# Heat-kernel residual and layernorm on 8 cores: x in four pieces, transposed rows of blocks 6, 7 and the last given by load

## The chip, the cores and the metric

The kernel runs on the 8 cores of one Trainium2 chip. Each core computes 512 of the 4096 output rows, on its own; no core reads what another wrote. The metric is the device time in microseconds (us) of the slowest core. Before the change the median of 3 runs is 243.47 us (243.1 to 245.44).

## The reference

```python
t_eff = jnp.clip(t[0], 1e-08, None)
x_spec = jnp.einsum('nk,nc->kc', adj, x)              # adj 4096x4096, x 4096x128
coefs = jnp.exp(-evals * t_eff)[:, None]
out = jnp.einsum('nk,kc->nc', adj, coefs * x_spec)
return _layernorm(x + out, axis=-1)
```

All is float32. The first product needs all of `adj` (64 MiB), the second only the core's own 512 rows of it, but transposed, with k on the partitions.

## The kernel before

Every core computes all of `x_spec`, so that nothing has to be exchanged, and reads all of `adj` for that. It walks over `adj` by blocks of columns: block 0 is 256 columns wide, blocks 1 to 7 are 512, and the last, block 8, is 256. A block comes as loads of 1 MiB (128 partitions by 2048 floats): loads 0 to 3 are block 0, then 8 loads for each of blocks 1 to 7 (load 36 begins block 5, 44 block 6, 52 block 7), and loads 60 to 63 are block 8. SyncE (SP) issues them in the order of `ARRIVALS` into a ring of 10 slots of 1 MiB, `raw`; before it fills a slot again it waits until what lay there has been used. A load is worked on as two chunks of 1024 columns (four smaller ones for the last load).

Precision comes from splitting: ScalarE (ACT) rounds each chunk to `a_hi` (L356), VectorE (DVE) makes `a_lo` = chunk minus `a_hi` (L431), and TensorE (PE) adds three products for each column tile into `y_ps`: x_hi with a_hi (L511), x_lo with a_hi (L512), x_hi with a_lo (L515). There are 7 buffers for split chunks, so ACT can be at most 7 chunks ahead of PE.

When a block is through, ACT copies `y_ps` to `y_sb` (L373), PE transposes it (`turn_y`, L546), DVE scales it by the exponentials (L448), ACT and DVE split it (`s_hi`, `s_lo`, L380 and L455), and PE does the second product, three matmuls for each 128 rows of k (L553, L554, L557), into `o_ps`. `turn_y(b)` stands after the sixth chunk of block b+1, and the second products of block b after that block's chunks 11 to 14; `turn_y(7)` stands after the fourth chunk of block 8.

The second product needs the own rows transposed, `at_hi` and `at_lo`. They come in one of two ways. For most blocks PE transposes them out of the block's own load (the fifth load of blocks 1 to 7, load 40 for block 5): `turn`, L536, four 128x128 transposes for each of the 4 tiles, one tile after each of the four chunks behind the own load. They go to PSUM, and ACT and DVE evict them (L366, L436). For the blocks in `GIVEN` the host has already transposed them, and a further load of 1 MiB, `adj_turned` (L316), brings them right behind the own load; ACT and DVE then read them from the ring, and SP waits at L308 for the last of these evictions before it reuses the slot. For a block that PE transposes, SP waits at L314 until its own load has been transposed.

x (2 MiB) comes in pieces between the first loads of `adj`, into the ring's slots 8 and 9, which `adj` first needs at its loads 8 and 9; ACT and DVE split it in 8 groups (L348, L425).

At the end come `turn_y(8)`, the last second products, four transposes of `o_ps` (L585), the layernorm of the 512 rows, and two stores.

```python
OWN_AT = [0] + [4] * 7 + [0]
GIVEN = [5, 6, 7]
...
X_PIECES = [(0, 4), (4, 16), (16, 32)]
X_AHEAD_OF = [(0, 0), (0, LOAD // 2), (2, 0)]
```

Of the kernel before, what the change touches and what calls it, by code (L numbers as in the profile page):

```python
# [25 lines left out]
P = 128  # L26
# [28 lines left out]
OWN_AT = [0] + [4] * 7 + [0]  # L55


GIVEN = [5, 6, 7]


ARRIVALS = []
for _b in range(BLOCKS):
    for _load in range(FIRST_LOAD[_b], FIRST_LOAD[_b + 1]):
        ARRIVALS.append(("adj", _load))
        if _b in GIVEN and _load == FIRST_LOAD[_b] + OWN_AT[_b]:
            ARRIVALS.append(("turned", _b))


# [2 lines left out]
    _size = LOAD // 2 if _load == 0 else LOAD // 4 if _load == LOADS - 1 else LOAD  # L71
    PIECE_TABLE += [(_load, _start, _size) for _start in range(0, LOAD, _size)]

X_PIECES = [(0, 4), (4, 16), (16, 32)]
X_AHEAD_OF = [(0, 0), (0, LOAD // 2), (2, 0)]


CHUNK = 1024
# [35 lines left out]
    return (group_of_load(load) * (LOAD // WIDTHS[0]) + start // WIDTHS[0]) // XT  # L114


def begins_x(c):
    return c < FIRST_CHUNK[1] and (c == 0 or x_group(c) != x_group(c - 1))


def turned_through(kt):
# [4 lines left out]
def plan():  # L126

    beside = {name: {} for name in ("turn", "evict", "copy_y", "turn_y", "scale", "high", "low", "second")}

    def add(name, c, what):  # L130
        beside[name].setdefault(c, []).append(what)

    for b in range(BLOCKS):
        after, tiles = FIRST_CHUNK[b + 1], WIDTHS[b] // P
        own = CHUNKS_THROUGH[own_load(b)]
        for j in range(tiles):
            if b not in GIVEN:
                add("turn", own + j, FIRST_KT[b] + j)
            add("evict", own + j + 3, FIRST_KT[b] + j)
        if b == LAST:  # L140
            continue

        copy, turn, scale, second = (-1, 3, 1, 7) if b == 0 else (2, 3, 5, 8) if b == LAST - 1 else (0, 5, 4, 11)
        add("copy_y", after + copy, b)
        add("turn_y", after + turn, b)
        add("scale", after + scale, b)
        add("high", after + scale + 1, b)
        add("low", after + scale + 1, b)
        for j in range(tiles):
            if b < LAST - 1 or j < 1:  # L150
                add("second", after + second + j, FIRST_KT[b] + j)
    return beside


def heat_layernorm(nc, x, adj, adj_turned, evals, t, out):
    beside = plan()

    with ExitStack() as ctx:
# [139 lines left out]
        @block.sync  # L298
        def _(sp):
            for at, (kind, number) in enumerate(ARRIVALS):  # L300
                if RAW - X_SLOTS <= at < RAW:

                    sp.wait_ge(x_lo_ready, (at - (RAW - X_SLOTS) + 1) * XG // X_SLOTS)
                if at >= RAW:
                    gone, left = ARRIVALS[at - RAW]
                    if gone == "turned":

                        sp.wait_ge(at_lo_ready, FIRST_KT[left + 1])  # L308
                    else:

                        sp.wait_ge(a_lo_ready, CHUNKS_THROUGH[left])
                        b = block_of_load(left)
                        if left == own_load(b) and b not in GIVEN:
                            sp.wait_ge(turned, turned_through(FIRST_KT[b + 1] - 1))  # L314
                if kind == "turned":
                    sp.dma_start(raw[:, at % RAW], adj_turned[GIVEN.index(number)]).then_inc(whole_loaded(kind, number)[0], 16)  # L316
                    continue
                for load, start, size in PIECE_TABLE:
                    if load != number:
                        continue  # L320
                    if (load, start) in X_AHEAD_OF:
                        k = X_AHEAD_OF.index((load, start))
                        first, end = X_PIECES[k]
                        sp.dma_start(x_raw(first, end), piece(x, first * C, end * C)).then_inc(x_loaded[k], 16)  # L324
                    sp.dma_start(raw[:, at % RAW, start:start + size], piece(adj[load], start, start + size)  # L325
                                 ).then_inc(loaded(load, start)[0], 16)

            sp.wait_ge(rows_ready_dve, OT // 2)
            sp.dma_start(out[:, OT // 2:], out_sb[:, OT // 2:]).then_inc(out_stored, 16)
            sp.wait_ge(out_stored, 32)  # L330
# [9 lines left out]
        def _(act):  # L340
# [41 lines left out]
            for c in range(-AHEAD, CHUNKS):  # L382
                h = c + AHEAD
                if h < CHUNKS:
                    if begins_x(h):
                        split_x_high(x_group(h))
                    if h == CHUNKS_THROUGH[1]:

                        act.wait_ge(t_ready, 1)
                        act.activation(coef[:], evals_sb[:], ACT.Exp, scale=neg_t[:]).then_inc(coef_ready, 1)  # L390

                        act.wait_ge(eps_ready, 1)
                        act.activation(std[:, :1], eps_sb[:], ACT.Sqrt).then_inc(root_tried, 1)
                    split_high(h)
# [23 lines left out]
        def _(dve):  # L418
# [39 lines left out]
            for c in range(-AHEAD, CHUNKS):  # L458
                h = c + AHEAD
                if h < CHUNKS:  # L460
                    if begins_x(h):
                        split_x_low(x_group(h))
                    if h == CHUNKS_THROUGH[0]:
                        dve.wait_ge(spectrum_loaded, 32)
                        dve.tensor_scalar(neg_t[:], t_sb[:], T_MIN, -1.0, ALU.max, ALU.mult).then_inc(t_ready, 1)
                    split_low(h)
# [164 lines left out]
```

## Time and profile before

| | |
|---|---|
| median of 3 runs | 243.47 us (243.1 to 245.44) |
| the profiled execution: its time | 244.68 us |
| its span on the slowest core, core 4 | 243.1 us |
| spans of all cores | 240.0 to 243.1 us |
| busy on core 4: PE, DVE, ACT | 226.9, 187.3, 162.8 us |
| read from HBM on a core | 72.37 MB |
| chain that ended last: PE, DMA | 51%, 33% |

The profile is one execution. Its time is 1.58 us more than the span of its slowest core, since something lies around the span, and 1.21 us more than the median. Stretches are given in us from the start of the span. Busy shares near 100% on PE and on the DMA engines at once are the thing to untangle here: which of the two is waited for changes from one part of the program to the next.

### The profile page before, as it was taken

The numbers are of one execution on the slowest core, as the hardware profiler recorded it, in microseconds if no ns is written. First come the engines' busy times: TensorE is split into PE (matmuls) and PEld (weight loads), VectorE is DVE, ScalarE is ACT, GpSimd is POOL, SyncE is SP. The second block draws the span as 40 slices with busy tenths as digits, with TensorE's granted clock in tenths as the row PEclk, the third lists the DMA queues.
The fourth block names the chain that finished last, engine by engine and source line by source line (L and its number), as shares of the span: only waits on it lengthen the run. The fifth ranks groups of instructions, "written<-read, shape, count | busy, mean of one in ns | idle before, by whom it ended". The sixth has DMA issues, their size and how long they took to land.

```text
span 243.1 us, 3806 instructions; the slowest of 8 cores (240.0 to 243.1 us)
## 1 busy us (share of the span) xinstructions
PE 226.9 (93%) x1104; PEld 185.7 (76%) x1104; DVE 187.3 (77%) x205; ACT 162.8 (67%) x200; POOL 0.7 (0%) x6
## 2 busy tenths in 40 slices
PE   4689999999999999999999999999999995999991
PEld 2678977788778888888888888888868874789960
DVE  1375997869997899699688868699577994699714
ACT  3558776759775886688577856597457874589212
POOL 1000000000000000000000000000000000000000
PEclk9999999999999999999999999999999999799998
DMA  5999999999999999999999999998999999992001
GB/s 147 321 305 353 325 338 348 333 340 338 345 346 329 345 329 326 359 337 350 328 344 321 360 341 340 345 344 313 319 326 337 346 321 284 337 324 99 3 0 44
DMA packets 11251, 72.87 MB, mean 300 GB/s; under 512 B 1504, under 2 KB 1760, under 8 KB 2784
## 3 DMA queue, kind: packets, MB, share of 16 engines
q1 hardware_dynamic: 10800, 72.49, 88.9%
q8 instruction: 10, 0.16, 0.3%
q10 hardware_dynamic: 432, 0.15, 0.2%
q14 instruction: 9, 0.07, 0.1%
HBM read 72.37 MB, written 0.26 MB: 299 GB/s over the span
## 4 chain that ended last, share of the span: by engine, by line
PE 51%; DMA 33%; DVE 4%; SPq 4%; ACT 4%; issue 3%; DVEq 0%; ACTq 0%
DMA raw<-adj 33%; PE y_ps L515 14%; PE y_ps L512 13%; PE y_ps L511 13%; PE turn_ps L536 3%; SPq L325 3%; DVE a_lo L431 3%; ACT a_hi L356 3%; PE o_ps L553 2%; PE o_ps L557 2%; PE o_ps L554 2%; DVE at_lo L436 1%; PE yt_ps L546 1%; ACT at_hi L366 1%; SPq L324 1%
## 5 line engine op out<-in xcount | busy, mean ns | idle before, releaser
L431 DVE TENSOR_TENSOR a_lo<-raw,a_hi 128x1024 fp32r<-128x1024 f32 (+1 forms) x131 | 152.5, 1196 | 37.2 <-ACT a_hi L356 36.5
L356 ACT ACTIVATE a_hi<-raw 128x1024 fp32r<-128x1024 f32 (+1 forms) x131 | 130.3, 1033 | 51.8 <-DMA raw<-adj 47.0
L511 PE MATMUL y_ps<-a_hi,x_hi 128*128 128x512 f32 (+1 forms) x288 | 106.8, 377 | 7.4 <-ACT a_hi L356 7.3
L512 PE MATMUL y_ps<-a_hi,x_lo 128*128 128x512 f32 (+1 forms) x288 | 104.7, 370 | 0.0
L515 PE MATMUL y_ps<-a_lo,x_hi 128*128 128x512 f32 (+1 forms) x288 | 82.1, 374 | 1.1 <-DVE a_lo L431 0.7
L511 PEld LDWEIGHTS y_ps<-a_hi,x_hi 128*128 128x128 f32 x288 | 55.2, 192 | 18.7 <-issue 10.0
L512 PEld LDWEIGHTS y_ps<-a_hi,x_lo 128*128 128x128 f32 x288 | 55.3, 192 | 8.7
L515 PEld LDWEIGHTS y_ps<-a_lo,x_hi 128*128 128x128 f32 x288 | 50.8, 191 | 14.2 <-issue 6.1
L380 ACT ACTIVATE s_hi<-s_sb 128x512 fp32r<-128x512 f32 (+1 forms) x9 | 5.2, 583 | 12.9 <-DVE s_sb L448 12.9
L553 PE MATMUL o_ps<-at_hi,s_hi 128*128 128x512 f32 x32 | 13.7, 428 | 0.0
L436 DVE TENSOR_TENSOR at_lo<-turn_ps,at_hi 128x512 fp32r<-128x512 f32 x20 | 13.6, 682 | 0.0
L554 PE MATMUL o_ps<-at_lo,s_hi 128*128 128x512 f32 x32 | 12.6, 394 | 0.0
L557 PE MATMUL o_ps<-at_hi,s_lo 128*128 128x512 f32 x32 | 12.2, 392 | 0.0
L536 PE MATMUL turn_ps<-ident,raw 128*128 128x128 f32 x80 | 12.0, 272 | 0.0
L366 ACT ACTIVATE at_hi<-turn_ps 128x512 fp32r<-128x512 f32 x20 | 11.6, 582 | 0.2 <-PE turn_ps L536 0.2
L536 PEld LDWEIGHTS turn_ps<-ident,raw 128*128 128x128 f32 x80 | 9.8, 140 | 2.2
L448 DVE TENSOR_TENSOR s_sb<-yt_ps,coef 128x512 f32<-128x512 f32 (+1 forms) x9 | 5.6, 626 | 6.8 <-PE yt_ps L546 6.8
L425 DVE TENSOR_TENSOR x_lo<-raw,x_hi 128x512 fp32r<-128x512 f32 x8 | 5.5, 685 | 4.3 <-ACT x_hi L348 4.3
L436 DVE TENSOR_TENSOR at_lo<-raw,at_hi 128x512 fp32r<-128x512 f32 x12 | 8.2, 685 | 0.0
L373 ACT ACTIVATE y_sb<-y_ps 128x512 f32<-128x512 f32 (+1 forms) x9 | 4.9, 540 | 4.6 <-PE y_ps L515 4.6
L366 ACT ACTIVATE at_hi<-raw 128x512 fp32r<-128x512 f32 x12 | 7.4, 614 | 0.0
L553 PEld LDWEIGHTS o_ps<-at_hi,s_hi 128*128 128x128 f32 x32 | 6.2, 193 | 1.3 <-issue 0.4
(38 smaller groups left out, 58.7 us busy)
## 6 DMA issues: line engine op xcount, KB each, us to landing
raw<-adj SPq DMA_DIRECT2D x62, 1024.0 KB, 22.9
raw<-adj_turned SPq DMA_DIRECT2D x3, 1024.0 KB, 26.7
raw<-adj SPq DMA_DIRECT2D x2, 512.0 KB, 7.0
raw<-x SPq DMA_DIRECT2D x1, 1024.0 KB, 13.7
raw<-adj SPq DMA_DIRECT2D x4, 256.0 KB, 21.5
raw<-x SPq DMA_DIRECT2D x1, 768.0 KB, 7.5
raw<-x SPq DMA_DIRECT2D x1, 256.0 KB, 3.2
out<-y_sb ACTq DMA_DIRECT2D x1, 128.0 KB, 1.8
```

What stands on the lines that cost most here:

```text
L325: sp.dma_start(raw[:, at % RAW, start:start + size], piece(adj[load], start, start + size)).then_inc(loaded(load, start)[0], 16)
L356: act.activation(split_chunk(a_hi, c), raw_chunk(c), ACT.Copy).then_inc(a_hi_ready, 1)
L366: act.activation(at_hi[:, kt % TURNED], turned_tile(kt), ACT.Copy).then_inc(at_hi_ready, 1)
L431: dve.tensor_tensor(split_chunk(a_lo, c), raw_chunk(c), split_chunk(a_hi, c).bitcast(F32), ALU.subtract).then_inc(a_lo_ready, 1)
L436: dve.tensor_tensor(at_lo[:, kt % TURNED], turned_tile(kt), at_hi[:, kt % TURNED].bitcast(F32), ALU.subtract).then_inc(at_lo_ready, 1)
L511: pe.matmul(y, x_hi[:, n], hi[:, columns], start=c == FIRST_CHUNK[b] and i == 0, stop=False)
L512: pe.matmul(y, x_lo[:, n], hi[:, columns], start=False, stop=False)
L515: last = pe.matmul(y, x_hi[:, n], lo[:, columns], start=False, stop=c == FIRST_CHUNK[b + 1] - 1 and i == len(tiles) - 1)
L536: last = pe.transpose(turn_ps[:, kt % OT, u * P:(u + 1) * P], raw[:, place("adj", own_load(b)), start:start + P], ident[:])
L553: pe.matmul(o_ps[:], spectrum(s_hi, kt), at_hi[:, kt % TURNED], start=False, stop=False)
L554: pe.matmul(o_ps[:], spectrum(s_hi, kt), at_lo[:, kt % TURNED], start=False, stop=False)
L557: pe.matmul(o_ps[:], spectrum(s_lo, kt), at_hi[:, kt % TURNED], start=False, stop=kt == KT - 1).then_inc(second_done, 1)
```

## The change

`GIVEN` becomes [6, 7, LAST]: block 5's rows are transposed by PE again, and those of block 8 are loaded. The load of block 8's rows is the last one of the ring, behind load 63, and only as wide as it has data: 1024 of 2048 columns, 0.5 MiB, for its 2 tiles. Its evictions stand at chunk CHUNKS-4 and CHUNKS-3, behind the split of the last chunk. x's third piece of 1 MiB becomes two of 0.5 MiB, one ahead of load 2 and one ahead of load 3, and ACT and DVE split both groups of x that a load needs ahead of that load's first chunk.

```diff
-GIVEN = [5, 6, 7]
+GIVEN = [6, 7, LAST]
...
-        if _b in GIVEN and _load == FIRST_LOAD[_b] + OWN_AT[_b]:
+        if _b in GIVEN and _load == (LOADS - 1 if _b == LAST else FIRST_LOAD[_b] + OWN_AT[_b]):
             ARRIVALS.append(("turned", _b))
...
-X_PIECES = [(0, 4), (4, 16), (16, 32)]
-X_AHEAD_OF = [(0, 0), (0, LOAD // 2), (2, 0)]
+X_PIECES = [(0, 4), (4, 16), (16, 24), (24, 32)]
+X_AHEAD_OF = [(0, 0), (0, LOAD // 2), (2, 0), (3, 0)]
...
-def begins_x(c):
-    return c < FIRST_CHUNK[1] and (c == 0 or x_group(c) != x_group(c - 1))
+
+X_SPLIT_AT = {0: [0], 2: [1]}
+for _load in range(1, FIRST_LOAD[1]):
+    X_SPLIT_AT[CHUNKS_THROUGH[_load - 1]] = [2 * _load, 2 * _load + 1]
...
-            add("evict", own + j + 3, FIRST_KT[b] + j)
+            add("evict", CHUNKS - AHEAD + j if b == LAST else own + j + 3, FIRST_KT[b] + j)
...
-                    sp.dma_start(raw[:, at % RAW], adj_turned[GIVEN.index(number)]).then_inc(whole_loaded(kind, number)[0], 16)
+                    width = OWN * WIDTHS[number] // P
+                    sp.dma_start(raw[:, at % RAW, :width], adj_turned[GIVEN.index(number)][:, :width]).then_inc(whole_loaded(kind, number)[0], 16)
...
-                    if begins_x(h):
-                        split_x_high(x_group(h))
+                    for g in X_SPLIT_AT.get(h, []):
+                        split_x_high(g)
```

DVE's loop has the same edit with `split_x_low`. The changed file's line numbers are 2 or 3 higher from there on, so L511 of before is L514 after, and L536 is L539.

On PE, around the second of block 5's four transposed tiles, this is the order before (y_ps is the first product, o_ps the second):

```order
L515 MATMUL y_ps<-a_lo,x_hi 128x512 x2
L511 MATMUL y_ps<-a_hi,x_hi 128x512
L512 MATMUL y_ps<-a_hi,x_lo 128x512
L511 MATMUL y_ps<-a_hi,x_hi 128x512
L512 MATMUL y_ps<-a_hi,x_lo 128x512
L515 MATMUL y_ps<-a_lo,x_hi 128x512 x2
L553 MATMUL o_ps<-at_hi,s_hi 128x512
L554 MATMUL o_ps<-at_lo,s_hi 128x512
L557 MATMUL o_ps<-at_hi,s_lo 128x512
```

The same place after the change:

```order
L518 MATMUL y_ps<-a_lo,x_hi 128x512 x2
L539 MATMUL turn_ps<-ident,raw 128x128 x4
L514 MATMUL y_ps<-a_hi,x_hi 128x512
L515 MATMUL y_ps<-a_hi,x_lo 128x512
L514 MATMUL y_ps<-a_hi,x_hi 128x512
L515 MATMUL y_ps<-a_hi,x_lo 128x512
L518 MATMUL y_ps<-a_lo,x_hi 128x512 x2
L539 MATMUL turn_ps<-ident,raw 128x128 x4
L556 MATMUL o_ps<-at_hi,s_hi 128x512
L557 MATMUL o_ps<-at_lo,s_hi 128x512
L560 MATMUL o_ps<-at_hi,s_lo 128x512
```

A group of four transposes has come in behind each of four chunks (two of them are seen here); in block 8 two such groups have gone.

On ACT, the end of the split of the last load and what follows it, before (last_loaded are the semaphores of the last load's four pieces):

```order
L356 ACTIVATE a_hi<-raw 128x512 [waits last_loaded3,chunk_done]
L366 ACTIVATE at_hi<-turn_ps 128x512 [waits turned,second_done] x2
L380 ACTIVATE s_hi<-s_sb 128x512 [waits s_scaled,second_done]
L373 ACTIVATE y_sb<-y_ps 128x256 [waits chunk_done,y_transposed]
L380 ACTIVATE s_hi<-s_sb 128x256 [waits s_scaled,second_done]
```

And after the change:

```order
L359 ACTIVATE a_hi<-raw 128x512 [waits last_loaded3,chunk_done]
L369 ACTIVATE at_hi<-raw 128x512 [waits raw_loaded6,second_done]
L383 ACTIVATE s_hi<-s_sb 128x512 [waits s_scaled,second_done]
L369 ACTIVATE at_hi<-raw 128x512 [waits raw_loaded6,second_done]
L376 ACTIVATE y_sb<-y_ps 128x256 [waits chunk_done,y_transposed]
L383 ACTIVATE s_hi<-s_sb 128x256 [waits s_scaled,second_done]
```

The first eviction of block 8's rows now waits for a load (raw_loaded6, the ring's last) and stands ahead of `s_hi` of block 7; the second stands behind it.

## Rows read from the trace of the kernel before

**Rows 1.** Span and mean granted PE clock by core.

```profile
core 4: 243.1 us, clock 0.990
...
core 6: 241.7 us, clock 0.993
```

**Rows 2.** The page's 40 slices of core 4, each 6.08 us.

```profile
PEclk9999999999999999999999999999999999799998
...
GB/s 147 321 305 353 325 338 348 333 340 338 345 346 329 345 329 326 359 337 350 328 344 321 360 341 340 345 344 313 319 326 337 346 321 284 337 324 99 3 0 44
```

**Rows 3.** Chain that ended last, core 4: start, duration, what.

```profile
39.57 0.70 PE y_ps L515 x2
...
132.92 0.45 PE turn_ps L536 x4
...
195.19 9.20 DMA raw<-adj
```

**Rows 4.** Timeline of PE, `turn_y` (L546), core 4: start, duration, instruction, [idle before].

```profile
118.63 0.60 PE L546 MATMUL yt_ps<-ident,y_sb 128*128 128x128 f32 x4
...
145.48 0.60 PE L546 MATMUL yt_ps<-ident,y_sb 128*128 128x128 f32 x4
...
170.43 0.60 PE L546 MATMUL yt_ps<-ident,y_sb 128*128 128x128 f32 x4
...
197.15 0.60 PE L546 MATMUL yt_ps<-ident,y_sb 128*128 128x128 f32 x4
...
225.33 0.60 PE L546 MATMUL yt_ps<-ident,y_sb 128*128 128x128 f32 x4
```

**Rows 5.** The same on core 6.

```profile
146.55 0.60 PE L546 MATMUL yt_ps<-ident,y_sb 128*128 128x128 f32 x4
...
171.49 0.60 PE L546 MATMUL yt_ps<-ident,y_sb 128*128 128x128 f32 x4
...
196.47 0.60 PE L546 MATMUL yt_ps<-ident,y_sb 128*128 128x128 f32 x4
...
223.51 0.63 PE L546 MATMUL yt_ps<-ident,y_sb 128*128 128x128 f32 x4 [0.75 <-ACT y_sb L373]
```

**Rows 6.** Timeline of PE around 205 us, core 4: load 57's first chunk.

```profile
205.72 0.47 PE L511 MATMUL y_ps<-a_hi,x_hi 128*128 128x512 f32 x1 [2.50 <-ACT a_hi L356]
...
207.05 0.86 PE L515 MATMUL y_ps<-a_lo,x_hi 128*128 128x512 f32 x2 [0.18 <-DVE a_lo L431]
```

**Rows 7.** The same on core 6.

```profile
204.59 0.47 PE L511 MATMUL y_ps<-a_hi,x_hi 128*128 128x512 f32 x1 [2.02 <-ACT a_hi L356]
...
205.92 0.70 PE L515 MATMUL y_ps<-a_lo,x_hi 128*128 128x512 f32 x2 [0.16 <-DVE a_lo L431]
```

**Rows 8.** Core 4 by stretch: length, busy PE PEld DVE ACT POOL, PEclk, DMA share, GB/s.

```profile
46.00:142.00 96.00, 95.85 (x458) 78.70 (x457) 83.24 (x83) 71.36 (x84) 0.00 (x0) 1.00 1.00 340
...
205.00:215.00 10.00, 9.10 (x32) 7.13 (x33) 7.20 (x7) 6.83 (x8) 0.00 (x0) 0.83 1.00 337
```

**Rows 9.** Timeline of SP, core 4: start and length of runs of DMA issues.

```profile
133.45 9.73 SPq L325 DMA_DIRECT2D raw<-adj  x8
148.22 0.33 SPq L316 DMA_DIRECT2D raw<-adj_turned  x1
166.37 5.14 SPq L325 DMA_DIRECT2D raw<-adj  x8
```

**Rows 10.** The page's costliest groups, the transposes: busy, mean ns of one, idle.

```profile
L536 PE MATMUL turn_ps<-ident,raw 128*128 128x128 f32 x80 | 12.0, 272 | 0.0
```

**Rows 11.** Timeline of ACT, core 4, early: start, duration, instruction, [idle before].

```profile
37.03 1.06 ACT L356 ACTIVATE a_hi<-raw 128x1024 fp32r<-128x1024 f32 x1 [1.31 <-DMA raw<-adj]
```

**Rows 12.** Timelines of ACT and PE, core 6, the end.

```profile
216.79 1.06 ACT L356 ACTIVATE a_hi<-raw 128x1024 fp32r<-128x1024 f32 x1 [1.70 <-DMA raw<-adj]
...
222.68 0.57 ACT L373 ACTIVATE y_sb<-y_ps 128x512 f32<-128x512 f32 x1
...
229.03 0.47 PE L553 MATMUL o_ps<-at_hi,s_hi 128*128 128x512 f32 x1
```

More of the change, by code:

```diff
@@ L460, in _ @@
                 if h < CHUNKS:
-                    if begins_x(h):
-                        split_x_low(x_group(h))
+                    for g in X_SPLIT_AT.get(h, []):
+                        split_x_low(g)
                     if h == CHUNKS_THROUGH[0]:
```

## The prediction

> **What bounds the kernel now.** I read the spans first, then the slices, then the chain, and last the timeline of PE by its marks. The slowest core is 4, with 243.1 us; core 6 has 241.7 [rows 1]. In the slices the loads run at about 340 GB/s nearly to the end, and PE's granted clock is full but for one place, the slice at about 207 us [rows 2]. Two things that both look busy need a view that says who waits for whom, and that is the chain. It is PE alone from 39.57 to 132.92 us; later it goes through a load issued at 195.19 that took 9.20 us to land, at 204.39 [rows 3]. So the kernel is bound by PE in its long middle, by the arrival of one load at 204, and by PE again to the end.
>
> The balance can be computed. A block that PE transposes takes 145.48 - 118.63 = 26.85 us from one `turn_y` to the next; block 5, whose rows are loaded, takes 170.43 - 145.48 = 24.95 us [rows 4]. A load of 1 MiB (1.049 MB) at 340 GB/s takes 3.08 us [rows 8], so 8 loads take 24.7 us, and 27.7 us where a load of turned rows is added. In the transposing blocks PE falls behind the loads by about 2.2 us a block and so builds up work that waits for it. In the three blocks with given rows the loads are slower than PE by 2.8 us a block and eat that stock. It lasts for block 5 and block 6 and is gone in block 7: PE stands idle 2.50 us for load 57's first chunk and 0.18 us for its low part [rows 6]. Behind that the clock was granted at 0.83 over 205 to 215 us [rows 8], the lower of its two levels (1.2 and 2.4 GHz) for a part of it: 10 x 0.17 = 1.7 us of PE's time lost. On core 6 the idle times are 2.02 and 0.16 us [rows 7], with 0.75 us more at `turn_y(7)` [rows 5].
>
> **The change, part by part.** Block 5 gets 16 transposes. The difference of the two block lengths above, 26.85 - 24.95 = 1.90 us, is their price with all that hangs on them, on PE, which is busy there without a gap. It lies on the path that sets the end.
>
> Block 5's 1 MiB load goes. Every load from 41 on comes one transfer earlier, 3.08 us. Load 57 landed at 204.39 and PE began it at 205.72, 1.33 us later [rows 3, 6]; now it lands at about 201.3 and could begin at 202.6.
>
> When does PE want it? From `turn_y(6)` on core 4 at 197.15 to the end of load 56 it worked until 205.72 - 2.50 = 203.22, so 6.0 us [rows 4, 6]. After the change `turn_y(5)` is at 145.48 + 26.85 = 172.33, `turn_y(6)` 24.95 later at 197.28, and load 57 is wanted at 203.3. It is there 0.7 us before. On core 6 the same sum is 146.55 + 26.85 + 24.95 = 198.35 [rows 5], wanted at 204.4 and there at about 201.5 (204.59 - 3.08), 2.9 us of room. So the wait at 205 goes, and the clock's fall with it: 4.4 us on core 4 (2.50 + 0.18 + 1.7).
>
> Block 8 loses 8 transposes. Four of them take 0.45 us in the chain [rows 3], so 0.9 us of PE is saved, again where PE has no gap.
>
> The sum for core 4: `turn_y(6)` to `turn_y(7)` was 225.33 - 197.15 = 28.18 us; less 2.50, 0.18, 1.7 and 0.9 it is 22.9. For core 6: 223.51 - 196.47 = 27.04, less 2.02, 0.16, 0.75 and 0.9, is 23.2. I take 23.1. From `turn_y(7)` to the end of the span core 4 takes 243.1 - 225.33 = 17.8 us. Core 4: 197.28 + 23.1 + 17.8 = 238.2. Core 6: 198.35 + 23.1 + 17.8 = 239.2. Core 6, whose `turn_y(4)` is the latest of the eight, becomes the slowest, and the gain on the chip's time is 243.1 - 239.2 = 3.9 us, not the 4.9 us of core 4. With the 1.58 us around the span this execution would give 240.8; the median of the runs shown is 1.21 us under the profiled one, so the forecast is 243.47 - 3.9 = 239.6 us.
>
> The load of turned rows for block 8 is 0.5 MiB, 1.5 us, behind load 63. The loads end in the slice from 218.8 to 224.9, at about 222 [rows 2]; now load 63 ends 3.1 us before that and the turned rows 1.6 us before, at about 220.5. ACT comes to them when it has split load 63. What waits behind that eviction is `s_hi` of block 7, and for it PE's second product at L553, 5.5 us behind `turn_y(7)` (229.03 against 223.51) [rows 5, 12]. On core 4 that is 220.4 + 5.5 = 225.9, and the eviction and `s_hi` take some 1.2 us together: they would have to begin by 224.7, 4 us after the landing. Cost nothing; its cover is PE's chunks of loads 62 and 63; if it were gone, each us late is a us. Bounds: 0 to 1.5.
>
> The next wait in line is `turn_y(7)` itself. On core 6 ACT was bound from load 61's landing (216.79) over its four evictions to the copy of y that ends at 223.25 [rows 12], 6.5 us. 3.08 us earlier is 220.2, and PE comes at 198.35 + 23.1 = 221.4. On core 4 the same gives 220.2 against 220.4, so there it may bind by some tenths, which core 6 hides.
>
> x in four pieces brings load 2 forward by 1.5 us and no later load. PE gains about a us in block 0, but at 37.03 ACT waits for a load again and splits it as soon as it lands [rows 11], and the chain is PE's only from 39.57 [rows 3]. The lead is lost in that wait: 0, at most 0.5 on the cores that wait least there, and 0.5 us the other way if the extra issue holds the first loads up.
>
> **A rule weighed.** The mean of one transpose in the groups is 272 ns [rows 10], but four in a row take 0.45 us in the chain, 0.11 each, since matmuls overlap. The sum goes by the latter and by the block lengths. The Trainium skill, "TensorE: Matmul & The Clock Gate", Part 4 (PE-mode transpose), gives about 275 ns for a 128x128 transpose in a kernel, most of it access latency. That agrees with the mean row; taken as throughput it would make block 5's sixteen cost 4.4 us and the eight removed give back 2.2, so 2.2 net where the rows say 1.0, and the gain 2.7 us.
>
> **Rivals.** (a) The load stream does not come forward by a whole transfer. The ring makes this possible: SP issued nothing from 148.5 to 166.37 [rows 9] because it waited for the evictions of block 5's turned rows, and the load issued at 195.19, behind block 6's, landed in 9.20 us, so with the ring almost empty. That wait stays for block 6. If load 57 comes only 1 us earlier, core 4 can begin it at 204.7 and wants it at 203.3: 1.4 us of idle time stay, and with the clock's fall 3.1, so it ends at 241.3 and the time is 241.7; if it comes no earlier at all, only the 0.9 us of block 8 are left, 242.6. So 240 to 242.6 us. For it: that wait is seen. Against: it too moves forward, since it hangs on load 54's landing. (b) Transposes cost 272 ns each [rows 10]: 243.47 - 2.7 = 240.8 us. The block lengths speak against it. (c) The tail binds: the turned rows or ACT's and DVE's last work hold `s_hi` up by 0.5 to 1.5 us: 240.1 to 241.1. (d) x gives something after all: 1 us, 238.6. (e) Slower than before: SP's wait for PE's transposes of load 40 (L314) empties the ring. In block 4 these ended at 132.92 + 0.45 [rows 3], 14.7 us behind `turn_y(3)`, and SP went on at 133.45 [rows 9]; in block 5 it is 145.48 + 14.7 = 160.2. The load issued then stands ten transfers ahead of the one that landed at 204.39, so the stream brings it at 204.39 - 10 x 3.08 = 173.6, and 9.2 us is what a load needs with the ring nearly empty: it decides from 164.4 on. Up to 4 us beyond, the transfer gained covers it; at 7 us beyond, load 57 lands 3.9 us later than it did, and the time is 243.47 + 3.9 - 0.9 = 246.5. Blocks 1 to 4 have this very wait and show 340 GB/s throughout [rows 8], and there are 4 us of room here.
>
> **How the numbers follow.** The forecast, PE without a gap from block 2 to the end, gets 0.58 and its own range is 238.5 to 240.7. (a) gets 0.15, (b) 0.04, (c) 0.11, (d) 0.07, (e) 0.05. Other runs of before lie 0.4 us under and 2.0 us over the median, and 1% is 2.4 us, about what a measurement here can tell from no change: faster means under 241.0 us. Forecast, (b), (c) and (d) lie there, 0.80, less 0.02 for their upper ends: 0.78. (a) is mostly within 1%, and with those 0.02 that makes 0.17. Slower is (e): 0.05. The range 238.2 to 242.2 holds the forecast, (b), (c), (d) in most and most of (a).
>
> **What would show it.** In the changed profile: `turn_y(4)` to `turn_y(5)` is 26.9 us, not 24.95; PE has no wait of over 0.3 us for ACT between 60 and 215 us, and the granted clock stays full there; `turn_y(7)` on core 4 stands near 220.4; from it to the end 17.8 us; the core whose `turn_y(4)` is latest is slowest; the turned rows land before 222. The prediction is wrong if PE still waits at load 57, if SP's issue behind load 40's transposes comes later than 164.4, or if `s_hi` of block 7 waits for the last load.

## The result, and the profile after

| | before | after |
|---|---|---|
| median of 5 runs | 243.47 us | 241.42 us |
| lowest to highest | 243.1 to 245.44 | 240.14 to 241.81 |
| profiled execution | 244.68 us | 241.5 us |
| its slowest core | core 4, 243.1 us | core 3, 239.9 us |

After over before is 0.9867, with an interval of 0.9828 to 0.9907: the kernel is 1.3% faster. In microseconds five runs leave the size loose: the medians lie 2.05 us apart (0.8%), the means 2.9, and 1.3% of 243.47 is 3.2. The forecast was 239.6 us, a gain of 3.9 and a ratio of 0.984. The sign held, and so did the full range of 238.2 to 242.2. The largest chance, 0.78, was on a time under 241.0 us: by the ratio a gain of more than 1% came, by the median, 241.42, it did not. 241.42 lies also outside the forecast's own range of 238.5 to 240.7. The size was too large by the medians and by the means; the interval of the ratio just includes 0.984.

The spans and granted clocks of the changed kernel, core by core:

```profile
core 0: 237.1 us, clock 0.996
...
core 3: 239.9 us, clock 0.988
core 4: 238.8 us, clock 0.998
core 5: 238.6 us, clock 0.994
...
core 7: 237.5 us, clock 0.986
```

From the page, core 3: busy time of each engine, the slices of the granted clock and of the load rate (6.0 us each), and the group of the transposes:

```profile
PE 224.6 (94%) x1112; PEld 185.0 (77%) x1112; DVE 187.3 (78%) x205; ACT 162.3 (68%) x200; POOL 0.7 (0%) x6
...
PEclk9799999999999999999999999999999999999997
...
GB/s 117 305 325 337 333 344 333 347 340 306 362 333 337 348 328 347 328 344 339 335 346 341 339 347 336 346 335 340 341 322 348 332 273 341 314 331 192 3 0 45
...
L539 PE MATMUL turn_ps<-ident,raw 128*128 128x128 f32 x88 | 13.2, 272 | 0.0
```

Against [rows 2] the 7 of the granted clock at about 207 us is gone. The loads end in the same slice by number, the 37th, but it begins at 215.9 us and not at 218.8, and 192 GB/s are left for it and not 99; at 340 GB/s that puts the end (an estimate from the slices) at 219.3 us on this core and at 220.6 on core 4 before. The transposes are 88 where they were 80 [rows 10]: 16 more in block 5, 8 fewer in block 8.

PE's timeline on core 3, the marks `turn_y` (L549; the columns are start, duration, instruction and idle time before it):

```profile
119.52 0.60 PE L549 MATMUL yt_ps<-ident,y_sb 128*128 128x128 f32 x4
...
146.37 0.60 PE L549 MATMUL yt_ps<-ident,y_sb 128*128 128x128 f32 x4
...
173.21 0.60 PE L549 MATMUL yt_ps<-ident,y_sb 128*128 128x128 f32 x4
...
198.16 0.60 PE L549 MATMUL yt_ps<-ident,y_sb 128*128 128x128 f32 x4
...
222.22 0.63 PE L549 MATMUL yt_ps<-ident,y_sb 128*128 128x128 f32 x4 [1.19 <-ACT y_sb L376]
```

The same on core 0, which never waits there:

```profile
196.78 0.60 PE L549 MATMUL yt_ps<-ident,y_sb 128*128 128x128 f32 x4
...
219.34 0.60 PE L549 MATMUL yt_ps<-ident,y_sb 128*128 128x128 f32 x4
```

These marks answer to [rows 4, 5]. Block 5 now takes 173.21 - 146.37 = 26.84 us, and block 6, still loaded, 24.95. From `turn_y(6)` to `turn_y(7)` core 0 needs 22.56 us and core 3 needs 24.06; before it was 28.2 on core 4 and 27.0 on core 6. Of the 1.5 us between those two cores, 1.19 are one wait: PE wants block 7's `y_sb`, and ACT has not copied it. From `turn_y(7)` to the end there are 17.7 us on core 3 and 17.8 on core 0, as before.

Why ACT is late on core 3 its own timeline shows:

```profile
215.51 1.06 ACT L359 ACTIVATE a_hi<-raw 128x1024 fp32r<-128x1024 f32 x1 [1.05 <-DMA raw<-adj]
216.47 0.62 ACT L369 ACTIVATE at_hi<-raw 128x512 fp32r<-128x512 f32 x1
216.99 1.05 ACT L359 ACTIVATE a_hi<-raw 128x1024 fp32r<-128x1024 f32 x1
217.94 0.62 ACT L369 ACTIVATE at_hi<-raw 128x512 fp32r<-128x512 f32 x1
218.46 1.05 ACT L359 ACTIVATE a_hi<-raw 128x1024 fp32r<-128x1024 f32 x1
219.41 0.62 ACT L369 ACTIVATE at_hi<-raw 128x512 fp32r<-128x512 f32 x1
219.93 1.57 ACT L359 ACTIVATE a_hi<-raw 128x1024 fp32r<-128x1024 f32 x2
221.39 0.58 ACT L376 ACTIVATE y_sb<-y_ps 128x512 f32<-128x512 f32 x1
```

ACT takes load 61 when it lands and then has no gap for 6.5 us until the copy ends at 221.97. The last split ahead of the copy (the second of the x2) is load 63's first piece. The same queue of 6.5 us stood on core 6 before [rows 12], where load 61 was taken at 216.79. So load 61's landing sets `turn_y(7)`, and on this core it came forward by little: the copy of y starts at 221.39, and on core 3 before it started at 221.88. Over the eight cores the start of that copy moved from a mean of 222.0 to 219.2 us, by 2.8, close to the transfer of 3.08; but core 3 got 0.5 of it, core 0 got 4.8.

SP's timeline on core 3, then on core 0 (start and length of runs of DMA issues):

```profile
161.18 9.72 SPq L328 DMA_DIRECT2D raw<-adj  x8
175.95 0.33 SPq L319 DMA_DIRECT2D raw<-adj_turned  x1
193.43 7.88 SPq L328 DMA_DIRECT2D raw<-adj  x10
```

```profile
174.56 0.33 SPq L319 DMA_DIRECT2D raw<-adj_turned  x1
190.25 7.58 SPq L328 DMA_DIRECT2D raw<-adj  x10
```

Block 5's wait ends at 161.18, below the 164.4 from which it would have hurt. Block 6's wait for the evictions of its turned rows ends at 193.43 on core 3 and between 190.25 and 191.38 on the other seven; the mean of the eight is 191.2, and before it was 193.9, so it moved by 2.8 us as the copy of y did. The last of these evictions stands in ACT's order behind the split of load 54's first chunk. On core 3 ACT had to wait for that load until 190.37, nearly as late as on the same core before (190.66):

```profile
190.37 1.06 ACT L359 ACTIVATE a_hi<-raw 128x1024 fp32r<-128x1024 f32 x1 [0.89 <-DMA raw<-adj]
```

```profile
190.66 1.06 ACT L356 ACTIVATE a_hi<-raw 128x1024 fp32r<-128x1024 f32 x1 [0.91 <-DMA raw<-adj]
```

On core 4 the load was there, and ACT waited for PE at that split, which began at 187.86. What the late wait does to the stream is seen in the stretch of 190 to 206 us (length, busy PE PEld DVE ACT POOL, granted clock, DMA share, GB/s), core 3, then core 0, then core 4:

```profile
190.00:206.00 16.00, 16.00 (x73) 13.05 (x72) 12.44 (x13) 10.23 (x12) 0.00 (x0) 1.00 0.90 312
```

```profile
190.00:206.00 16.00, 16.00 (x74) 13.25 (x73) 11.96 (x12) 9.75 (x11) 0.00 (x0) 1.00 1.00 345
```

```profile
190.00:206.00 16.00, 16.00 (x74) 13.24 (x73) 11.07 (x12) 9.51 (x11) 0.00 (x0) 1.00 0.99 312
```

On core 3 the DMA engines stood idle for a tenth of 16 us, 1.6 us; on core 0 not at all. But core 4 moved 312 GB/s too, with a share of 0.99. So a core can fall behind without any idle time of its DMA engines, and the 1.6 us account for less than half of the 4.0 us by which ACT takes load 61 later on core 3 (215.51) than on core 0 (211.54). PE is busy through the whole stretch on all three, at the full clock of 2.4 GHz.

### The profile page after: what moved, and what is told of

It reads as the page before. It is cut to its first block, busy times and chain, and to the rows that moved or that the text cites. A ratio compares the mean times of both kernels' runs of the same rounds, so it can differ in the third digit from the quotient of the medians.

```text
span 239.9 us, 3826 instructions; the slowest of 8 cores (237.1 to 239.9 us)
## 1 busy us (share of the span) xinstructions
PE 224.6 (94%) x1112; PEld 185.0 (77%) x1112; DVE 187.3 (78%) x205; ACT 162.3 (68%) x200; POOL 0.7 (0%) x6
## 4 chain that ended last, share of the span: by engine, by line
PE 44%; DMA 40%; DVE 5%; SPq 4%; issue 3%; ACT 3%; DVEq 0%; ACTq 0%
DMA raw<-adj 40%; PE y_ps L518 12%; PE y_ps L514 11%; PE y_ps L515 11%; SPq L328 3%; DVE a_lo L434 3%; PE turn_ps L539 3%; ACT a_hi L359 2%; PE o_ps L556 2%; PE o_ps L560 2%; PE o_ps L557 2%; DVE at_lo L439 1%; PE yt_ps L549 1%; SPq L327 1%; DVE stats L481 0%
## 5 line engine op out<-in xcount | busy, mean ns | idle before, releaser
L514 PE MATMUL y_ps<-a_hi,x_hi 128*128 128x512 f32 (+1 forms) x288 | 106.1, 375 | 5.8 <-ACT a_hi L359 5.8
L518 PE MATMUL y_ps<-a_lo,x_hi 128*128 128x512 f32 (+1 forms) x288 | 81.2, 371 | 0.7 <-DVE a_lo L434 0.3
L514 PEld LDWEIGHTS y_ps<-a_hi,x_hi 128*128 128x128 f32 x288 | 54.8, 190 | 16.2 <-issue 7.5
L439 DVE TENSOR_TENSOR at_lo<-turn_ps,at_hi 128x512 fp32r<-128x512 f32 x22 | 15.0, 683 | 0.0
L556 PE MATMUL o_ps<-at_hi,s_hi 128*128 128x512 f32 x32 | 13.7, 428 | 0.0
L539 PE MATMUL turn_ps<-ident,raw 128*128 128x128 f32 x88 | 13.2, 272 | 0.0
L539 PEld LDWEIGHTS turn_ps<-ident,raw 128*128 128x128 f32 x88 | 10.9, 140 | 2.7
L369 ACT ACTIVATE at_hi<-turn_ps 128x512 fp32r<-128x512 f32 x22 | 12.8, 581 | 0.0
L451 DVE TENSOR_TENSOR s_sb<-yt_ps,coef 128x512 f32<-128x512 f32 (+1 forms) x9 | 5.7, 628 | 8.7 <-PE yt_ps L549 8.7
L560 PEld LDWEIGHTS o_ps<-at_hi,s_lo 128*128 128x128 f32 x32 | 6.0, 188 | 1.3
L556 PEld LDWEIGHTS o_ps<-at_hi,s_hi 128*128 128x128 f32 x32 | 6.0, 189 | 1.1 <-issue 0.4
L439 DVE TENSOR_TENSOR at_lo<-raw,at_hi 128x512 fp32r<-128x512 f32 x10 | 6.8, 683 | 0.0
```

The costliest lines, as they stand in the source:

```text
L369: act.activation(at_hi[:, kt % TURNED], turned_tile(kt), ACT.Copy).then_inc(at_hi_ready, 1)
L439: dve.tensor_tensor(at_lo[:, kt % TURNED], turned_tile(kt), at_hi[:, kt % TURNED].bitcast(F32), ALU.subtract).then_inc(at_lo_ready, 1)
L514: pe.matmul(y, x_hi[:, n], hi[:, columns], start=c == FIRST_CHUNK[b] and i == 0, stop=False)
L518: last = pe.matmul(y, x_hi[:, n], lo[:, columns], start=False, stop=c == FIRST_CHUNK[b + 1] - 1 and i == len(tiles) - 1)
L539: last = pe.transpose(turn_ps[:, kt % OT, u * P:(u + 1) * P], raw[:, place("adj", own_load(b)), start:start + P], ident[:])
L556: pe.matmul(o_ps[:], spectrum(s_hi, kt), at_hi[:, kt % TURNED], start=False, stop=False)
```

## The experiments

Twelve kernels, each timed over five rounds in three groups. A group ran on one chip with its own runs of before, and the chips differ: before took 249.17 us beside the first group, 248.51 beside the second and 244.17 beside the third. So ratios to before are compared, and microseconds only within a group.

| kernel | group | median, us | ratio to before | interval |
|---|---|---|---|---|
| block 5 loaded again | 1 | 248.41 | 0.9964 | 0.9935 to 0.9993 |
| block 8 transposed again | 1 | 245.68 | 0.9871 | 0.9843 to 0.9899 |
| x in three pieces again | 1 | 245.54 | 0.9875 | 0.9838 to 0.9911 |
| before with x in four pieces | 1 | 249.16 | 1.0001 | 0.9969 to 1.0033 |
| the change itself | 2 | 245.19 | 0.9873 | 0.9828 to 0.9919 |
| copy of y two chunks earlier | 2 | 243.87 | 0.9823 | 0.9771 to 0.9876 |
| the same, scaling one chunk earlier | 2 | 244.11 | 0.9814 | 0.9772 to 0.9857 |
| before with 16 idle transposes | 2 | 248.72 | 1.0000 | 0.9969 to 1.0031 |
| before without block 5's rows | 3 | 241.15 | 0.9879 | 0.9855 to 0.9903 |
| copy and scaling, evictions earlier | 3 | 239.46 | 0.9820 | 0.9792 to 0.9849 |
| copy and scaling, block 6 transposed | 3 | 241.40 | 0.9893 | 0.9869 to 0.9916 |
| copy and scaling, block 8 transposed | 3 | 241.01 | 0.9871 | 0.9844 to 0.9897 |

### Which part of the change carries it

Block 5's rows by load again, the rest of the change kept:

```diff
-GIVEN = [6, 7, LAST]
+GIVEN = [5, 6, 7, LAST]
```

> The change with block 5's transposed rows loaded again (given: 5, 6, 7 and the last). Forecast's theory (the gain is the load stream that comes one transfer earlier behind load 40): the stream is as before up to load 63, PE waits again 2 to 3 us at load 57 and its clock falls behind that on most cores; only block 8's two groups of transposes (0.9 us) are saved, 242.6 us, ratio 0.996. Rival 'the last block's part makes the gain': 241.4 us, ratio 0.987, with or without the wait at load 57. Rival 'x in four pieces makes the gain': 241.4 too.

Measured 0.9964. PE waits again for load 57, on all eight cores, 1.87 to 3.04 us; this is its timeline on the slowest, core 6:

```profile
208.84 0.47 PE L514 MATMUL y_ps<-a_hi,x_hi 128*128 128x512 f32 x1 [3.04 <-ACT a_hi L359]
```

Six cores wait at about 179 us as well, 0.32 to 1.62 us. The two versions below, on the same chip and with block 5 transposed, have 0.9871 and 0.9875. So taking block 5's load out of the stream is worth some 0.9% of the change's 1.3%. The 0.4% that stays (0.9 us) is hardly clear of noise, since the interval reaches 0.9993; it has the size of block 8's transposes, which would count while load 57 is PE's wait, but no run here takes it apart.

Block 8 transposed as before, block 5 as in the change:

```diff
-GIVEN = [6, 7, LAST]
+GIVEN = [6, 7]
...
-            add("evict", CHUNKS - AHEAD + j if b == LAST else own + j + 3, FIRST_KT[b] + j)
+            add("evict", own + j + 3, FIRST_KT[b] + j)
```

> The change with the last block's rows transposed by PE again (given: 6 and 7). Forecast's theory: no wait at load 57, two groups of transposes are back on PE's path: between 0.3 us (if on the slowest core they fill the time in which turn_y(7) waited for ACT's copy of y, 1.2 us in the changed kernel's profile) and 0.9 us slower than the change, 241.7 to 242.3 us, ratio 0.993 to 0.995 against the kernel before. Rival 'the last block's part makes the gain': 243.5 us, ratio 1.000.

Measured 0.9871, where 0.993 to 0.995 was expected. Part of that miss is the base: the expectation went from the median of 241.42 us, and from the change's ratio of 0.9867 the same 0.3 to 0.9 us give 0.988 to 0.990, of which the interval of 0.9843 to 0.9899 shuts out the upper end only. Nor is there a sign of a loss: against the version below, which keeps block 8's load on the same chip, it is 0.1 us by the medians. The 0.9 us can hide in the wait for the copy of y: six of the eight cores still have it at `turn_y(7)`, 0.38 to 1.27 us. All wait for load 57 first, 0.57 to 1.88 us, and core 5, the slowest, has the longest of these and none for the copy; so on that core they don't hide there.

x as before (with the split of its groups), the rest kept:

```diff
-X_PIECES = [(0, 4), (4, 16), (16, 24), (24, 32)]
-X_AHEAD_OF = [(0, 0), (0, LOAD // 2), (2, 0), (3, 0)]
+X_PIECES = [(0, 4), (4, 16), (16, 32)]
+X_AHEAD_OF = [(0, 0), (0, LOAD // 2), (2, 0)]
...
```

> The change with x in its three pieces of before. Forecast's theory (x in four pieces gains nothing, since a wait for loads 5 to 12 takes the lead away): as the change, ratio 0.985 to 0.989. Rival 'x carries its 1 us through': 242.4 us, ratio 0.991 to 0.995.

And the other way round, x's four pieces alone, in the kernel before:

```diff
-X_PIECES = [(0, 4), (4, 16), (16, 32)]
-X_AHEAD_OF = [(0, 0), (0, LOAD // 2), (2, 0)]
+X_PIECES = [(0, 4), (4, 16), (16, 24), (24, 32)]
+X_AHEAD_OF = [(0, 0), (0, LOAD // 2), (2, 0), (3, 0)]
...
```

> The kernel before with x in four pieces and nothing else changed. Forecast's theory: 243.5 us, ratio 0.999 to 1.001, turn_y(1) as before at 63.6 to 65.7 us by core. Rival 'x carries its lead through': 242.5 us; but even then the wait for load 57 behind it would swallow it, so that this run alone does not part them, its turn_y(1) does: 1 us earlier.

Measured 0.9875 and 1.0001. x gives nothing that can be told, with the change or without. The mark that was to part the two theories agrees: on this chip `turn_y(1)` is at a mean of 65.8 us over the eight cores with four pieces alone and of 65.6 in the version with three, so four pieces bring it no earlier. In the two profiles of before and after it is at 64.5 and 64.8.

### What block 5's transposes cost, and what its load costs

The first adds the price without the gain: before, with 16 transposes of the identity on PE behind block 5's chunks, and its load kept:

```diff
+            def idle_turn(j):
+                pe.wait_ge(at_lo_ready, FIRST_KT[5])
+                for u in range(OT):
+                    pe.transpose(turn_ps[:, j, u * P:(u + 1) * P], ident[:], ident[:])
...
+                if 0 <= c - CHUNKS_THROUGH[own_load(5)] < 4:
+                    idle_turn(c - CHUNKS_THROUGH[own_load(5)])
```

> The kernel before with 16 more transposes on PE in block 5, of the identity matrix, into the turn buffers, used by nobody; block 5's rows are still loaded. This is the change's price without its gain. Theory: turn_y(4) to turn_y(5) is 26.85 us, and the 1.9 us go into the wait at load 57, which falls from 2 to 2.9 us to 0.3 to 1.0; with so short a wait the clock keeps its full level on more cores; ratio 0.994 to 1.000. Rival (PE's price stands at the end): 1.9 us more, ratio 1.008.

Measured 1.0000. The 16 transposes take their 1.9 us of PE, but PE still waits for load 57 behind them, here on the slowest core, core 1:

```profile
201.08 0.60 PE L551 MATMUL yt_ps<-ident,y_sb 128*128 128x128 f32 x4
...
210.07 0.47 PE L511 MATMUL y_ps<-a_hi,x_hi 128*128 128x512 f32 x1 [2.67 <-ACT a_hi L356]
```

On the other seven that wait is 1.39 to 2.29 us. That is longer than the 0.3 to 1.0 expected, and no profile of before was taken on this chip to say how long it was without the transposes; the time alone shows that their 1.9 us did not add to it. Work that is put ahead of a wait of PE costs nothing while the wait is longer than it.

The second takes the load away and adds no transposes; ACT and DVE evict a constant buffer in its place:

```diff
-        if _b in GIVEN and _load == FIRST_LOAD[_b] + OWN_AT[_b]:
+        if _b in GIVEN[1:] and _load == FIRST_LOAD[_b] + OWN_AT[_b]:
...
+            if block_of_kt(kt) == GIVEN[0]:
+                return stand_in[:]
```

> The kernel before without block 5's load of turned rows and without transposes for it: ACT and DVE evict a constant buffer in their place, so block 5's second product is not the reference's. This is the change's gain without its price. Theory: loads from 41 on land 3.1 us earlier; PE comes to load 57 1.9 us sooner than in the change and so waits again there, 1 to 2 us, bound by the load; at the end ACT's copy at turn_y(7) binds as in the change: ratio 0.984 to 0.989, no more than the change got. Rival (PE's 1.9 us for block 5's transposes are still paid in full in the change): 1.9 us faster than the change, ratio 0.979.

Measured 0.9879, no better than the change (0.9867 and, on a second chip, 0.9873), though PE has 1.9 us less to do in block 5; it has 0.9 us more in block 8, whose rows it transposes here as in the kernel before. The expected rival, 0.979, lies outside the interval. The time comes back as waits. On the slowest core, core 6, it is load 57:

```profile
202.95 0.47 PE L517 MATMUL y_ps<-a_hi,x_hi 128*128 128x512 f32 x1 [1.40 <-ACT a_hi L359]
```

Two more cores wait there 0.76 and 0.80 us, and seven wait 0.30 to 1.02 us for the copy of y at `turn_y(7)`. So the gain of the change is the 3 us of stream that it frees. Its transposes cost little on top of that: less than their 1.9 us, though how much less the intervals of 0.2 to 0.4% do not say.

### What binds at the end

The change itself ran beside these (its own timing in this group):

> The change itself, unedited, as the yardstick for the others on this chip: ratio 0.987 to the kernel before, as measured first. In its profile PE should wait for nothing between turn_y(1) and load 57, and on the cores with the latest loads PE should wait 1 to 1.5 us at turn_y(7) for ACT's copy of y.

Measured 0.9873, the ratio of the first measurement within 0.001, beside a before that is 5 us slower; the medians lie 3.3 us apart here. The prediction's sign of being wrong, a wait of PE at load 57, is seen on this chip: five cores wait for load 57, 0.28 to 2.54 us, the longest on core 5, the slowest of all:

```profile
206.08 0.47 PE L514 MATMUL y_ps<-a_hi,x_hi 128*128 128x512 f32 x1 [2.54 <-ACT a_hi L359]
```

So the change does not end that wait on every chip. All eight cores wait at `turn_y(7)` for the copy of y, 0.7 to 2.4 us. Core 6 is the longest, PE's waits summed up (us in total, times, longest):

```profile
PE yt_ps L549 <- ACT y_sb L376: 2.4, 1, 2.4
```

The copy of block 7's y put two chunks earlier in ACT's order, ahead of the split of load 62's last chunk and of load 63's first piece:

```diff
-        copy, turn, scale, second = (-1, 3, 1, 7) if b == 0 else (2, 3, 5, 8) if b == LAST - 1 else (0, 5, 4, 11)
+        copy, turn, scale, second = (-1, 3, 1, 7) if b == 0 else (0, 3, 5, 8) if b == LAST - 1 else (0, 5, 4, 11)
```

> The change with ACT's copy of block 7's y two chunks earlier in its order (ahead of the split of load 62's second chunk and load 63's first piece). Theory (what cut the gain is ACT's copy of y at turn_y(7), 1.2 us of wait on the slowest core): turn_y(7) waits for nothing, PE comes up to 1.2 us sooner to block 7's second product at L556, where s_hi and s_lo (ready within 0.1 us of it before) take over 0.3 to 0.9 us of it; 0.3 to 0.9 us faster than the change, ratio 0.983 to 0.986. Rival (the wait at turn_y(7) is covered by what follows, or PE alone sets the end): as the change, 0.987.

Measured 0.9823, that is 1.3 us under the change on the same chip by the medians. The two intervals overlap (0.9771 to 0.9876 and 0.9828 to 0.9919), so this pair alone doesn't settle it; the two further versions with the early copy and block 8's load, below, come out at 0.9814 and 0.9820. The wait at `turn_y(7)` is 0 to 0.6 us, and behind it a new one comes up on seven of the cores, `s_hi` of block 7 at the second product. Core 6, PE's waits:

```profile
PE o_ps L556 <- ACT s_hi L383: 0.6, 1, 0.6
PE yt_ps L549 <- ACT y_sb L376: 0.4, 1, 0.4
```

ACT itself is waiting there, for DVE's scaling at L451, which stands in DVE's order behind the low parts of the last load's pieces. The changed kernel shows the same queue on core 3 (DVE, then ACT):

```profile
221.89 3.62 DVE L434 TENSOR_TENSOR a_lo<-raw,a_hi 128x1024 fp32r<-128x1024 f32 x5
225.43 0.68 DVE L451 TENSOR_TENSOR s_sb<-yt_ps,coef 128x512 f32<-128x512 f32 x1
```

```profile
223.43 0.62 ACT L369 ACTIVATE at_hi<-raw 128x512 fp32r<-128x512 f32 x1
226.26 0.63 ACT L383 ACTIVATE s_hi<-s_sb 128x512 fp32r<-128x512 f32 x1 [2.21 <-DVE s_sb L451]
```

So the scaling goes one chunk earlier too:

```diff
-        copy, turn, scale, second = (-1, 3, 1, 7) if b == 0 else (2, 3, 5, 8) if b == LAST - 1 else (0, 5, 4, 11)
+        copy, turn, scale, second = (-1, 3, 1, 7) if b == 0 else (0, 3, 4, 8) if b == LAST - 1 else (0, 5, 4, 11)
```

> The same copy two chunks earlier, and DVE's scaling of block 7 and the split of its s one chunk earlier, ahead of the last piece's a_lo. Theory: the whole wait of turn_y(7) is saved, since s_lo is ready 0.6 us sooner too: 0.8 to 1.2 us faster than the change, ratio 0.982 to 0.984. Rival: as the change.

Measured 0.9814, the lowest ratio of all. The waits at L556 are gone and those at `turn_y(7)` are 0.41 us at most. Against the version above the medians say +0.2 us and the ratios -0.1%: the scaling alone has no gain that can be told. The three versions with the early copy and block 8's load (0.9814 to 0.9823) are the best of the study, at 1.8% under before where the change alone is at 1.3%. What is left on this chip is load 57, 0.93 to 1.59 us on four cores.

### Where the loads stop binding

With copy and scaling moved, the given blocks' turned rows are evicted two chunks earlier, so that SP's wait in block 6 ends sooner:

```diff
-            add("evict", CHUNKS - AHEAD + j if b == LAST else own + j + 3, FIRST_KT[b] + j)
+            add("evict", CHUNKS - AHEAD + j if b == LAST else own + j + (1 if b in GIVEN else 3), FIRST_KT[b] + j)
...
```

> The change with the early copy and scaling, and the evictions of blocks 6 and 7 two chunks earlier, so that SP may fill the slot of block 6's turned rows one load sooner. Theory: the wait that PE still has at load 57 on slow cores (0.9 to 1.6 us there) comes from the nearly empty ring; load 57 is issued about 3 us sooner and the gap ahead of its landing falls by 0.5 us; ratio 0.978 to 0.982 where the version without it has 0.981. Rival (the stream runs at the rate that the memory gives and the ring costs nothing): 0.981, same landing of load 57.

Measured 0.9820. SP goes on at 187.6 to 188.7 us, on core 3 at

```profile
188.40 10.97 SPq L328 DMA_DIRECT2D raw<-adj  x10
```

and the stretch in which the changed kernel's core 3 had a DMA share of 0.90 has 1.00:

```profile
190.00:206.00 16.00, 16.00 (x74) 13.25 (x73) 11.64 (x12) 9.56 (x10) 0.00 (x0) 1.00 1.00 340
```

PE waits for nothing from block 2 to `turn_y(7)` on any core, and the eight spans lie between 236.6 and 237.9 us. The stall of the ring is gone, but the ratio is that of the version without this edit (0.9814, on another chip, where four cores waited for load 57). So no gain of the earlier evictions is seen; since the version without them was not run on this chip, their worth stays open.

Then block 6 transposed as well, so that only blocks 7 and 8 are loaded:

```diff
-GIVEN = [6, 7, LAST]
+GIVEN = [7, LAST]
...
```

> The change with the early copy and scaling, and block 6's rows transposed by PE too (given: 7 and the last). PE does another 1.9 us, the loads come another 3.1 us earlier. Theory (after the change PE sets the end, nearly without waits): slower by 1.9 us less the 0 to 1.6 us of waits left at load 57 and turn_y(7), ratio 0.982 to 0.988. Rival (the load stream still sets the end on this chip): faster, 0.975.

Measured 0.9893, 1.9 us above the version with earlier evictions on the same chip, which is the length of the 16 transposes (the two also differ in when the given rows are evicted). Its slowest core, core 2, has no wait either, and the 16 transposes stand in its stretch from 60 to 220 us as busy PE, with the DMA share down to 0.96:

```profile
60.00:220.00 160.00, 160.00 (x771) 133.18 (x770) 137.57 (x138) 117.11 (x139) 0.00 (x0) 1.00 0.96 326
```

Last, block 8 transposed again, with copy and scaling moved:

```diff
-GIVEN = [6, 7, LAST]
+GIVEN = [6, 7]
...
-            add("evict", CHUNKS - AHEAD + j if b == LAST else own + j + 3, FIRST_KT[b] + j)
+            add("evict", own + j + 3, FIRST_KT[b] + j)
...
```

> The change with the early copy and scaling, but the last block's rows transposed by PE as before the change (given: 6 and 7). In the change itself this part gave nothing (ratio 0.987 with and without). Theory: its 0.9 us went into the wait at turn_y(7); with that wait gone it counts, so this is 0.5 to 0.9 us slower than the version with the last block given, ratio 0.983 to 0.985 against 0.981. Rival (eight transposes cost nothing there): 0.981.

Measured 0.9871 against 0.9820 in the same group, 1.5 us. From `turn_y(6)` to `turn_y(7)` all eight cores take 23.4 us, and 22.55 in the version with earlier evictions; core 0 of the two:

```profile
197.58 0.60 PE L549 MATMUL yt_ps<-ident,y_sb 128*128 128x128 f32 x4
...
221.00 0.60 PE L549 MATMUL yt_ps<-ident,y_sb 128*128 128x128 f32 x4
```

```profile
196.96 0.60 PE L549 MATMUL yt_ps<-ident,y_sb 128*128 128x128 f32 x4
...
219.51 0.60 PE L549 MATMUL yt_ps<-ident,y_sb 128*128 128x128 f32 x4
```

That is 0.87 us for the eight transposes, the 0.9 of the prediction. The two kernels also differ in the evictions of blocks 6 and 7, so the other 0.7 us of the medians are not settled. With the wait for the copy gone the 0.87 us count in full in the marks; with the wait in place no loss was seen on the chip of the first group, though its intervals would leave room for one.

## Why the prediction was right in sign and too large in size

**Block 5's 16 transposes, 1.90 us.** Held: 26.84 to 26.87 us from `turn_y(4)` to `turn_y(5)` on the cores. The rival of 272 ns each is out: the mean row still says 272, the marks say 0.12. The Trainium skill, "TensorE: Matmul & The Clock Gate", Part 4 (PE-mode transpose), gives about 275 ns for one 128x128 transpose in a kernel; the 272 of the mean row agrees. What sixteen of them cost among other matmuls the block lengths decide. That these 1.90 us lie "on the path that sets the end" is not so plain: without them and without the load the time was no shorter (0.9879), since PE ran into other waits.

**The load of block 5, 3.08 us, and the wait at load 57.** Held as the cause, by the undone load (0.9964) and by the load taken away alone (0.9879). In the first profile of the changed kernel no core waits for ACT at load 57, and the granted clock is full from 205 to 215 us on all of them. On the second chip five cores still wait there, up to 2.54 us. "Every load from 41 on comes one transfer earlier" was right as a mean, 2.8 us at the copy of y, and not for each core. One reading was off: "It lasts for block 5 and block 6". In [rows 4] block 6 took core 4 197.15 - 170.43 = 26.72 us and not 24.95, and the 1.8 us lie there in small pieces, of which its timeline lists two, 0.16 and 0.17 us; on six of the eight cores block 6 was 0.3 to 1.8 us too long before. The sum took 24.95 for after all the same, and that came on every core.

**SP's wait for PE's transposes, the slower rival.** Out: it ended at 161.18, with 3.2 us to spare.

**x in four pieces, 0.** Held twice, by the times and by `turn_y(1)`.

**The turned rows of block 8, 0.** Held: ACT evicts them without a wait for the load (223.43 on core 3), and `s_hi` of block 7 waits for DVE's scaling, not for the load. PE has no wait at L556. The loads' end "at about 222" was read too late: 99 GB/s in that slice put it near 220.6.

**Block 8's 0.9 us and the next wait in line.** Here the prediction failed. It wrote "so 0.9 us of PE is saved, again where PE has no gap", and of the copy of y at `turn_y(7)` that "it may bind by some tenths, which core 6 hides". There was a gap: on core 3 the copy held PE up by 1.19 us, on core 5 by 1.05, on three others by 0.24 to 0.47, and on the chip of the second group by 0.7 to 2.4 on all eight. While it binds, work taken off PE ahead of it only lengthens the wait; the times agree with that (block 8 transposed again: 0.9871 against 0.9873) but their intervals, 0.3 to 0.5% each way, could hide the 0.9 us. Moving the copy gives 0.5%. The step behind it is that all cores were given the same 3.08 us. The core with the latest `turn_y(4)` was the slowest, as forecast (146.37 on core 3), but the sum assumed that it would have an early load 61 as well; it had the latest one. So its being the slowest was in part luck: less its wait of 1.19 us it would end at 238.7, level with core 4.

**The sum.** For the slowest core it was 198.35 + 23.1 + 17.8 = 239.2; the trace has 198.16 + 24.06 + 17.7 = 239.9. A core that never waits takes 22.6 in the middle and not 23.1 (core 0), so the term held a slack of 0.5 that hid part of the miss. By the profiled execution the forecast was 240.8 and 241.5 came, 0.7 us off. The other 1.1 us of the 1.8 lie between that execution and the medians: before lay 1.21 us above its median, and the forecast kept that; after lay 0.08 above. So 3.2 us between the spans became 2.05 us between the medians of five. Whether 2.05 is the truer size is open: the means give 2.9, and the second chip gave 3.3 by its medians. Nor is core 3 the slowest as a rule: it is so in the profiled execution only, and over the five executions the slowest core's span lies between 238.6 and 240.2 us, with the forecast's 239.2 among them. The size alone would not show that a step was wrong; the waits in the traces do.

**The rivals.** (a), the stream not forward by a whole transfer, happened nearly to its full extent on one core of eight (0.5 us at the copy of y), and its effect went by `turn_y(7)` and not by load 57. Block 6's wait of SP, which the prediction named for it, was late there because load 54 was: ACT had it only 0.3 us sooner than before. The wait then added at most 1.6 us of idle time on the DMA engines. (c), the tail binds, had about the right size (0.5 to 1.5 us, where core 3 waited 1.19; its time of 240.1 to 241.1 lies under 241.42) and the wrong tensor: neither the turned rows nor `s_hi` but the copy of y ahead of them. Together they were given 0.26, too little. Why load 54 landed late on core 3 in that one execution is open: core 3 had the latest `turn_y(5)` (173.21), but core 4 was 0.25 us ahead of it and its SP went on 2 us earlier (191.38), so a late PE alone doesn't explain it, and no run here was made for it.

## What to carry to other kernels

When a stall is removed, work out for each core, and not for the slowest alone, what is next in line, and add up the wait that is next before crediting work that is taken off the engine ahead of it: 0.9 us of PE time gave nothing that could be told with the next wait in place, and their full length in the marks without it. Small copies that an engine needs soon should not stand in another engine's order behind splits whose data has just landed; moving one by two chunks gave 0.5%, beside the 1.3% of the whole change. Tie a forecast to the median by more than one execution, since the profiled one can lie 1.2 us above it, and the medians of five runs were themselves 1 us off the means.

## What was not expected of the hardware

Before the change the wait at load 57 was followed by the lower granted clock on six cores and not on the other two, and the length of the wait doesn't sort them. Core 6 stood idle 2.02 us [rows 7] and had the full clock behind it; core 7 stood idle 1.92 us and had 0.84 over the same 4 us (before, core 6 and then core 7, from 206 to 210 us):

```profile
206.00:210.00 4.00, 4.00 (x18) 3.33 (x19) 3.27 (x3) 2.59 (x3) 0.00 (x0) 1.00 0.99 328
```

```profile
206.00:210.00 4.00, 4.00 (x16) 3.24 (x15) 3.20 (x3) 3.00 (x4) 0.00 (x0) 0.84 0.99 334
```

And the chips differ by more than the change gives: the same kernel before took 244.17 us on one of the three chips of the experiments and 248.51 and 249.17 on the others, 2% apart (243.47 in the first measurement). The ratio of the change to it was 0.987 both beside 243.47 and beside 248.51.
